# Narrow attentions with spread rows: queries and keys placed by zero-one products in four row groups, instead of copied to per-head stacks by DMA

## The chip, the cores and the metric

The kernel runs on the 8 cores of one Trainium2 chip. Each core takes one sequence of the batch (512 tokens of 128 features) through all eight layers; nothing passes between cores. The metric is the device time in microseconds of the slowest core. A chip has two dies, cores 0 to 3 and 4 to 7. The engines of a core are named as in the profile: PE multiplies matrices (PEld is its loading of the stationary operand), DVE, ACT and POOL work on vectors, SP issues DMAs.

## The reference, cut to what matters

```python
x = x + patch_attention(norm(x))          # 16 heads of 8, within patches of 128 tokens
x = x + product_key_ffn(norm(x))
x = x + wide_attention(norm(x))           # 16 heads of 64
x = x + product_key_ffn(norm(x))
x = x + attention_a(norm(x))              # 16 heads of 8, over all 512 tokens
x = x + linear_ffn(norm(x))
x = x + attention_b(norm(x))              # the same shape, weights interleaved by head
x = x + linear_ffn(norm(x))

def narrow_attention(x):                  # the three attentions with heads of 8
    q, k, v = heads(x @ Wq + bq), heads(x @ Wk + bk), heads(x @ Wv + bv)
    scores = einsum('bhqd,bhkd->bhqk', q, k) * 8 ** -0.5
    return (softmax(scores) @ v) @ Wo + bo

def linear_ffn(x):                        # per core its own W1, W2
    return (x @ W1.T + b1) @ W2.T + b2
```

(Each attention in the original hands its own sequence to `norm`, a layer norm without scale.) All data is float32.

## The kernel before

`build` runs eight stages one after the other: patch, ffn0, wide, ffn1, attn1, lin0, attn2, lin1. Each stage is a block with one instruction stream per engine, held together by semaphores, and ends in a barrier of all engines (line 50). The order within each stream is written out by hand. PSUM is eight banks of 512 floats per partition.

The three narrow attentions share `narrow_attention`. Its tokens are the 512 of the core; `local` (patch only) means that a query tile of 128 sees only its own key tile, otherwise each sees all 512 keys. The steps of a stage:

- **Head of the stage.** DVE and POOL form the normalised tile `xn` (L600, L595); PE transposes it (L435), ACT copies it out (`xnT`, L308), PE projects queries, keys and values (L439 to L443). Queries and keys are split in two float32r parts, `part_a` rounded by ACT (L313) and `part_b`, the rest, by DVE (L358).
- **Stacks.** Two SBUF buffers of 128 rows x 16 heads x 512, `stackQ` and `stackK`, hold for each head the rows that a score product contracts: queries as a, a, b and keys as a, b, a, eight rows each, then zeros, and in row 127 the maximum of the query (stackQ) against -1 (stackK). Six DMAs of 256 KB (L258) and one of 32 KB (L143), all from SP, lay them out after the projections; PE waits for all of them (`rows_in`). The zeros are memsets, done for patch by POOL, DVE and ACT at the kernel's start, and for attn1 and attn2 by POOL in ffn1 (L132).
- **Scores twice.** For each head PE forms the scores without the last row (L464 local, L466), DVE reduces their row maxima (L374, L378), PE transposes the maxima (L473), DVE copies them (L386) and SP puts them into row 127 by a small DMA (L271). Later PE forms the scores again, transposed and with row 127, so that the maximum is subtracted (L486, L489), and ACT takes the exponential (L321). PE's stream alternates a product for a maximum of a head `LEAD` heads ahead (8 in patch, 3 otherwise) with one for the exponential of the current one. Both have three PSUM banks.
- **Values.** With every head from the fifth on, one key tile of the group of four heads before is multiplied by its probabilities (L505, L508): four products of 32 output rows each, one per head. Groups are then transposed back, normalised and projected (L517, L392, L395, L553, L557).

In the hole in which PE waits for the stacks, patch also turns and folds the similarity weights of the first FFN (L668, L672), and attn1 folds the linear FFN's two matrices (L1071 to L1078). In patch, `keep_clock_up` (L450) adds one unused product per head in the leading part.

## Time and profile before

| | |
|---|---|
| median of 3 runs | 609.21 us (605.10 to 610.11) |
| span of the profiled execution, core 3, the slowest of 8 | 604.0 us |
| spans of all cores | 598.4 to 604.0 us |
| PE busy | 425.1 us, 70% |
| DVE busy | 311.5 us, 52% |
| ACT busy | 251.6 us, 42% |
| POOL busy | 156.6 us, 26% |
| DMA moved | 11.48 MB in 18878 packets |

The profiled execution has only its span as a time; the runs' median is 5.2 us above it. The page gives busy time, the granted clock of PE in tenths of full speed, and groups of instructions with what ended the idle time before each. The stages begin at 0, 105.3, 165.3, 313.3, 374.7, 480.1, 488.9 and 593.0 us. A row of the timeline that says x4 covers that many instructions merged; its second number is the time from the first one's start to the last one's end.

### The profile page before, as it was taken

The page shows a single profiled execution, that of the slowest core. Times are in us where ns is not written, and L with a number is a line of the kernel's source. Part 1 is how long each engine was busy: PE and PEld are TensorE (multiplying, and loading weights), DVE is VectorE, ACT ScalarE, POOL GpSimd, SP SyncE. Part 2 cuts the span into 40 slices and gives each one's busy share as a digit, 9 for nine tenths or more (in the row PEclk, how much of TensorE's full clock was granted, in tenths as well). Part 3 has the DMA queues.
Part 4 walks back from the last instruction along what each step waited for, and adds up shares of the span by engine and source line. Part 5 has one row for each costly group of instructions (what it writes and reads, how often), then busy time and mean ns, then how long its engine had stood idle before and what let it go on. Part 6 is the DMA issues. An engine that isn't in the chain of part 4 may idle for free. (4 is left out here: it accounts for less than half of the span.)

```text
span 604.0 us, 6224 instructions; the slowest of 8 cores (598.4 to 604.0 us)
## 1 busy us (share of the span) xinstructions
PE 425.1 (70%) x2132; PEld 259.0 (43%) x2132; DVE 311.5 (52%) x703; ACT 251.6 (42%) x453; POOL 156.6 (26%) x120
## 2 busy tenths in 40 slices
PE   0406987757857899999957687506999560199983
PEld 0306864327834455556533287303454240044522
DVE  7103411699468666665237993205984230098812
ACT  3200232375246777774404670100867120057650
POOL 9600000652030655555516656000000020000001
PEclk9855556679959999999988689755999755599996
DMA  3751000600000000000013000251000005300000
GB/s 87 122 70 16 1 2 0 141 1 2 0 0 1 0 2 0 2 1 2 0 40 27 1 1 1 37 56 14 2 1 2 2 1 63 41 1 2 1 1 17
DMA packets 18878, 11.48 MB, mean 19 GB/s; under 512 B 11024, under 2 KB 15888, under 8 KB 18848
## 3 DMA queue, kind: packets, MB, share of 16 engines
q1 hardware_dynamic: 18176, 9.58, 10.6%
q0 software_dynamic: 672, 1.51, 1.3%
q8 instruction: 17, 0.28, 0.2%
q14 instruction: 13, 0.11, 0.1%
HBM read 5.91 MB, written 0.26 MB: 10 GB/s over the span
## 5 line engine op out<-in xcount | busy, mean ns | idle before, releaser
L378 DVE TENSOR_REDUCE attn_rowmax<-banks 128x1 f32<-128x512 f32 x128 | 80.3, 674 | 61.3 <-PE banks L466 61.3
L321 ACT ACTIVATE attn_probs<-banks 128x512 f32<-128x512 f32 x128 | 70.2, 599 | 93.3 <-PE banks L489 93.0
L466 PE MATMUL banks<-attn_stackK,attn_stackQ 127*128 127x512 f32 x128 | 62.0, 510 | 54.0 <-DMA attn_stackK<-attn_k_b 53.1
L466 PEld LDWEIGHTS banks<-attn_stackK,attn_stackQ 127*128 127x128 f32 x128 | 26.4, 208 | 86.5 <-DMA attn_stackK<-attn_k_b 28.4
L1426 DVE TENSOR_REDUCE wide_rowmax<-banks 128x1 f32<-128x512 f32 x64 | 43.9, 691 | 31.9 <-PE banks L1526 31.5
L592 POOL MEMSET lin_power<- 128x4 f32 x2 | 0.2, 101 | 199.3 <-POOLq L50 199.3
L489 PE MATMUL banks<-attn_stackQ,attn_stackK 128*128 128x512 f32 x128 | 50.7, 411 | 1.1 <-ACT attn_probs L321 0.9
L1359 ACT ACTIVATE wide_probs<-banks 128x512 f32<-128x512 f32 x64 | 36.8, 596 | 31.3 <-PE banks L1555 29.1
L464 PE MATMUL banks<-patch_stackK,patch_stackQ 127*128 127x128 f32 x64 | 17.5, 424 | 27.2 <-DMA patch_stackK<-patch_k_b 27.2
L1305 POOL TENSOR_TENSOR wide_part_sums<-wide_probs 128x512 f32<-128x512 f32 x15 | 19.1, 1274 | 66.4 <-ACT wide_probs L1359 66.4
L321 ACT ACTIVATE patch_probs<-banks 128x512 f32<-128x512 f32 x16 | 9.6, 597 | 61.0 <-PE banks L486 61.0
L1569 PE MATMUL banks<-wide_probs,wide_v 128*64 128x512 f32 x128 | 34.3, 616 | 0.0
L374 DVE TENSOR_REDUCE patch_rowmax<-banks 128x4 f32<-128x512 f32 x16 | 11.1, 692 | 43.0 <-PE banks L464 43.0
L508 PE MATMUL banks<-attn_probs,attn_v_one 128*32 128x512 f32 x256 | 32.9, 602 | 0.0
L995 PE MATMUL banks<-ffn_diag,ffn_gate 128*128 128x128 f32 x256 | 30.1, 276 | 2.3 <-DVE ffn_gate L920 2.3
L794 POOL TENSOR_TENSOR ffn_pair<-ffn_sim 128x2048 f32<-128x2048 f32 x8 | 30.1, 3774 | 5.3 <-ACT ffn_sim L823 5.3
L995 PEld LDWEIGHTS banks<-ffn_diag,ffn_gate 128*128 128x128 f32 x256 | 29.5, 192 | 4.1 <-DVE ffn_gate L920 2.6
L1526 PE MATMUL banks<-wide_k_aa,wide_q_ab 128*128 128x512 f32 x64 | 27.0, 430 | 4.0 <-ACT wide_k_aa L1344 1.5
L912 DVE SCALAR_TENSOR_TENSOR ffn_gate<-ffn_pair,ffn_best,ffn_gate 128x512 f32<-128x512 f32 x32 | 29.3, 972 | 0.0
L489 PEld LDWEIGHTS banks<-attn_stackQ,attn_stackK 128*128 128x128 f32 x128 | 24.1, 192 | 10.5 <-issue 5.0
L464 PEld LDWEIGHTS banks<-patch_stackK,patch_stackQ 127*128 127x128 f32 x64 | 15.4, 330 | 28.5 <-issue 28.5
L1554 PE MATMUL banks<-wide_q_ab,wide_k_aa 128*128 128x512 f32 x64 | 26.3, 411 | 0.5 <-ACT wide_probs L1359 0.5
(252 smaller groups left out, 838.3 us busy)
## 6 DMA issues: line engine op xcount, KB each, us to landing
attn_stackQ<-attn_q_a SPq DMA_DIRECT2D x4, 256.0 KB
attn_stackK<-attn_k_a SPq DMA_DIRECT2D x4, 256.0 KB
patch_stackQ<-patch_q_a SPq DMA_DIRECT2D x2, 256.0 KB
patch_stackK<-patch_k_a SPq DMA_DIRECT2D x2, 256.0 KB
wide_w_q_whole<-in_L_attn_b_kernel_dram SPq DMA_DIRECT2D x1, 512.0 KB, 5.3
wide_w_k_whole<-in_L_attn_b_kernel_dram SPq DMA_DIRECT2D x1, 512.0 KB, 7.1
wide_w_wv<-in_L_attn_b_kernel_dram SPq DMA_DIRECT2D x1, 512.0 KB, 7.2
wide_w_wo<-in_L_attn_b_WO_dram SPq DMA_DIRECT2D x2, 256.0 KB, 5.9
```

What stands on the lines that cost most here:

```text
L321: act.activation(probs[:, head % SLOTS, SEQ * unit:SEQ * (unit + 1)], ps_exp[(UNITS * head + unit) % 3], ACT.Exp, scale=D ** -0.5).then_in ...
L378: dve.tensor_reduce(rowmax[:, slot, col + u:col + u + 1], ps_max[(UNITS * head + u) % 3], AX.X, ALU.max).then_inc(max_done, 1)
L464: last = pe.matmul(bank[:, tile(t)], q[:, tile(t)], k[:, tile(t)], start=True, stop=True)
L466: last = pe.matmul(bank[:], q[:, tile(u)], k, start=True, stop=True)
L489: last = pe.matmul(bank, stackK[:, head, tile(u)], stackQ[:, head, :], start=True, stop=True)
L508: last = pe.matmul(pv_banks[group][32 * j:32 * (j + 1), :], lhs, probs[:, head % SLOTS, SEQ * kt:SEQ * (kt + 1)], start=(kt == 0), stop=(k ...
L794: pool.tensor_tensor(pair[:, n], sim[:, n, 0, :, 0:ROWS].unsqueeze(3) .to_broadcast([P, PK_HEADS, ROWS, KEYS]), sim[:, n, 1].unsqueeze(2). ...
L912: dve.scalar_tensor_tensor(gate[:, b, h, :], pair[:, n, h].rearrange("p a k -> p (a k)"), best[:, n, h, TOP - 1:TOP], gate[:, b, h, :], AL ...
L995: last = pe.matmul(ps_gate[b][:, P * c:P * (c + 1)], gate[:, b, h, P * c:P * (c + 1)], diag[:, b, h, :], start=(h == 0), stop=(h == PK_HEA ...
L1359: act.activation(probs[:, pair % 2, h, SEQ * kt:SEQ * (kt + 1)], ps_exp[j % 2], ACT.Exp, scale=SCALE)\
L1426: dve.tensor_reduce(rowmax[:, pair % 2, unit:unit + 1], ps_max[unit % 2], AX.X, ALU.max)\
L1569: last = pe.matmul(ps_pv[D * j:D * (j + 1), :], v[:, kt, D * head:D * (head + 1)], probs[:, pair % 2, j, SEQ * kt:SEQ * (kt + 1)], start=( ...
```

## The change

The stacks, their memsets and their seven DMAs go. A new class `Spread` holds a zero-one matrix made once from the identity. A head's three groups of eight rows and its maximum row now fit 32 rows, and four heads share a tile of 128 rows: `k_rows` and `q_rows`, four groups each. For each group of four heads PE multiplies 32 rows of `part_a` and of `part_b` by the matrix (two accumulating products of 512 columns, L461), which puts each row where the score product wants it; ACT (and DVE for the first queries) copies the result out of PSUM, adding -1 in the maximum row of the keys. In patch a score product contracts the 32 rows of one head; a step has two heads and alternates products of two heads for the maximum with two for the exponential. In attn1 and attn2 a product contracts 64 rows, two heads, with the other head's queries masked to zero: `q_rows` has two kinds, by parity of the head, and heads run in the order 0, 2, 1, 3 of a group, so that the product for a maximum and the neighbouring one for an exponential use different halves. `LEAD` is 3 steps everywhere, `keep_clock_up` is gone. The value bias is folded into the output bias by one product. The query projection is made in two halves of 256 columns. The folding of weights moves into the stages that use them, ffn0 and lin0.

```diff
 class NarrowWeights:
-        for tile, src in ((self.bv, w["bv"]), (self.bo, w["bo"])):
-            sp.dma_start(tile[:], src.partition_broadcast(P)).then_inc(self.vo_loaded, 16)
+        sp.dma_start(self.bv[:], w["bv"], allow_slow_non_contiguous=True).then_inc(self.vo_loaded, 16)
+        sp.dma_start(self.bo[:], w["bo"].partition_broadcast(P)).then_inc(self.vo_loaded, 16)
...
+class Spread:
+    D = P // HEADS
+    MAX_ROW = 3 * D
+    PARTS = {"q": ((0, 2), (1,)), "k": ((0, 1), (2,))}
...
+    def set_constants(self, pool):
+        pool.memset(self.matrix[:].bitcast(F32), 0.0).then_inc(self.matrix_zero, 1)
+
+    def set_values(self, pool):
+        pool.memset(self.v_one[:], 0.0).then_inc(self.v_zero, 1)
+        pool.wait_ge(self.v_zero, 1)
+        pool.memset(self.v_one[:, :, :, self.D:self.D + 1], 1.0).then_inc(self.v_zero, 1)
...
+    GROUP, LEAD, AHEAD = 4, 3, 2
+    STEPS = HEADS // 2 if local else HEADS
+    UNITS = 2 if local else TILES
+    ORDER = tuple(range(HEADS)) if local else tuple(GROUP * g + j for g in range(GROUPS) for j in (0, 2, 1, 3))
...
         @block.sync
-            def stack(n, part, done, rows):
-                sp.wait_ge(done, 1)
-                for row in rows:
-                    tile = stackQ if n == "q" else stackK
-                    sp.dma_start(tile[D * row:D * (row + 1), :, :].bitcast(F32),
-                                 part[:].bitcast(F32)).then_inc(rows_in, 16)
...
+            for step in range(STEPS):
...
+                sp.wait_ge(misc_free, misc.index(f"max{step}") + 1)
+                sp.dma_start(rows.bitcast(F32), maxT[:, step % 2, :].bitcast(F32)).then_inc(maxrow_in[step % 2], 16)
...
         @block.gpsimd
-                buffers.clear(pool, stackK, slice(14, 16))
-                buffers.clear(pool, stackQ, slice(0, 4))
             norms.pool_part(pool)
-                buffers.clear(pool, stackQ, slice(4, 16))
-                buffers.set_constants(pool)
+            if start is not None:
+                spread.set_values(pool)
...
         @block.vector
-                for n in range(2):
-                    dve.tensor_copy(w[:, n, :].rearrange("p (d h) -> p d h", d=D),
-                                    raw[:, n, :].rearrange("p (h d) -> p d h", d=D)).then_inc(w_ready, 1)
...
         @block.tensor
+            def spread_group(n, group):
+                rows = slice(32 * group, 32 * (group + 1))
+                for part, done in ((part_a, a_done), (part_b, b_done)):
+                    index = 0 if part is part_a else 1
+                    pe.wait_ge(done[n], 1)
+                    last = pe.matmul(ps_spread[n, group], spread.of(n, index)[rows, :], part[n][rows, :],
+                                     start=(index == 0), stop=(index == 1))
+                last.then_inc(spread_full, 1)
...
+            spread_group("k", 0)
+            spread_group("q", 0)
...
+            def operands(step, unit):
+                head = heads_at(step)[unit if local else 0]
+                j = head % GROUP
+                rows = slice(32 * j, 32 * (j + 1)) if local else slice(64 * (j // 2), 64 * (j // 2 + 1))
+                return q_rows[rows, head // GROUP, kind_of(head), :], k_rows[rows, head // GROUP, :]
...
+            def score_pairs(max_step, exp_step):
...
+                for t in range(TILES):
+                    for unit in range(UNITS):
+                        if max_step is not None:
+                            last = scores_for_max(max_step, unit, t)
...
+                        if exp_step is not None:
+                            last = scores_for_exp(exp_step, unit, t)
...
+            def score_units(max_step, exp_step, units):
+                for unit in units:
+                    if max_step is not None:
+                        wait_for_max(max_step, unit)
+                        scores_for_max(max_step, unit).then_inc(max_full, 1)
+                    if exp_step is not None:
+                        wait_for_exp(exp_step, unit)
+                        scores_for_exp(exp_step, unit).then_inc(exp_full, 1)
...
-            pe.wait_ge(rows_in, 16 * 6)
...
-def product_key_ffn(nc, stage, x, ident, banks, weights, constants=None, load_later=None):
+def product_key_ffn(nc, stage, x, ident, banks, weights, fold=False, load_later=None):
...
+            if fold:
+                weights.turn_on_tensor(pe, sets[0], ident)
             pe.wait_ge(weights_in, n_loads * 16)
...
             last.then_inc(xnT_full, 1)
+            if fold:
+                weights.fold_on_tensor(pe, sets[0])
             pe.wait_ge(xnT_done, 1)
...
-def linear_ffn(nc, stage, x, ident, banks, weights, out_dram=None, stored=None):
+def linear_ffn(nc, stage, x, ident, banks, weights, fold=False, out_dram=None, stored=None):
...
+            if fold:
+                weights.tensor_part(pe, fold_banks, ident)
             for t in range(TILES):
                 pe.wait_ge(xn_done, t + 1)
```

How the instructions move, at the places that matter. First PE's stream at the head of patch, from the transposes of `xn` to the first score products, before:

```order
L435 MATMUL banks<-ident,patch_xn 128x128 x4
L439 MATMUL banks<-patch_xnT,patch_w 128x512
L440 MATMUL banks<-patch_xnT,patch_w 128x512
L443 MATMUL banks<-patch_w_raw,patch_xnT 128x128 x4
L668 MATMUL banks<-ident,ffn_w_wq 128x128 x4
L668 MATMUL banks<-ident,ffn_w_keys 128x128 x4
L668 MATMUL banks<-ident,ffn_w_down 128x128 x4
L672 MATMUL banks<-ffn_w_keysT,ffn_w_wqT 128x128 x4
L464 MATMUL banks<-patch_stackK,patch_stackQ 128x128 x4
```

and in the changed kernel:

```order
L441 MATMUL banks<-ident,patch_xn 128x128 x4
L451 MATMUL banks<-patch_xnT,patch_w_raw 128x256 x2
L453 MATMUL banks<-patch_xnT,patch_w_raw 128x512
L466 MATMUL banks<-patch_w_raw,patch_w_bv 128x128
L461 MATMUL banks<-patch_k_a,spread_matrix 128x512
L461 MATMUL banks<-patch_k_b,spread_matrix 128x512
L461 MATMUL banks<-patch_q_a,spread_matrix 128x512
L461 MATMUL banks<-patch_q_b,spread_matrix 128x512
L473 MATMUL banks<-patch_w_raw,patch_xnT 128x128 x4
```

After these stand two more spread groups (four rows of L461) and then the first eight score products (L512); the FFN's folding is gone from here. Second, what SP issues in patch after the loads, before:

```order
L258 DMA patch_stackQ<-patch_q_a 8x16x512 x2
L258 DMA patch_stackK<-patch_k_a 8x16x512 x2
L258 DMA patch_stackQ<-patch_q_b 8x16x512
L258 DMA patch_stackK<-patch_k_b 8x16x512
L143 DMA patch_stackK<-patch_minus_one 1x16x512
L271 DMA patch_stackQ<-patch_maxT 1x16x128 x4
```

where the changed kernel has one kind of DMA left, eight times (behind the last load):

```order
L729 DMA ffn_w_keys<-in_L_ffn_keys_dram 64x64 x8
L263 DMA patch_q_rows<-patch_maxT 2x4x128 x8
L191 UNCONDITIONAL_BRANCH
L856 UNCONDITIONAL_BRANCH
L1283 DMA wide_w_q_whole<-in_L_attn_b_kernel_dram 128x16x64
```

Third, PE's stream at the head of ffn0, which has the folding in the changed kernel (before, it began with the transposes of `ffn_xn`):

```order
L748 MATMUL banks<-ident,ffn_w_wq 128x128 x4
L748 MATMUL banks<-ident,ffn_w_keys 128x128 x4
L748 MATMUL banks<-ident,ffn_w_down 128x128 x4
L1052 MATMUL banks<-ident,ffn_xn 128x128 x4
L754 MATMUL banks<-ffn_w_keysT,ffn_w_wqT 128x128 x4
L1059 MATMUL banks<-ffn_w_w_sim,ffn_xnT 128x512 x2
```

The products by `w_sim` (L1059) now stand behind the folding that makes it.

## Rows read from the trace of the kernel before

**Rows 1.** Time by stretch: us, then each engine's busy time (instructions), granted clock, DMA share, GB/s.

```profile
0.20:50.25 50.05, 8.43 (x36) 5.28 (x36) 13.70 (x19) 9.99 (x10) 23.73 (x32) 0.76 0.51 89
50.25:61.41 11.16, 11.13 (x53) 11.16 (x54) 5.72 (x9) 0.00 (x0) 0.00 (x0) 0.50 0.01 2
61.41:94.60 33.19, 30.87 (x196) 24.37 (x195) 7.47 (x15) 9.94 (x17) 0.00 (x0) 0.50 0.01 1
...
105.34:165.31 59.97, 44.62 (x228) 31.80 (x228) 45.57 (x138) 28.91 (x57) 22.46 (x11) 0.84 0.17 36
...
313.30:374.65 61.35, 45.00 (x228) 32.19 (x228) 47.29 (x138) 28.93 (x57) 38.60 (x16) 0.81 0.12 17
374.65:412.89 38.24, 9.57 (x40) 6.38 (x40) 4.92 (x17) 3.51 (x7) 2.38 (x3) 0.63 0.37 42
412.89:420.26 7.37, 7.33 (x15) 3.66 (x15) 6.53 (x13) 0.00 (x0) 0.00 (x0) 0.50 0.00 0
420.26:431.96 11.70, 11.52 (x42) 6.26 (x43) 11.70 (x23) 9.73 (x18) 0.00 (x0) 0.92 0.01 2
431.96:461.59 29.63, 29.34 (x159) 14.60 (x159) 24.62 (x49) 19.69 (x37) 0.00 (x0) 1.00 0.01 2
...
488.93:526.00 37.07, 6.75 (x20) 3.82 (x20) 4.54 (x16) 2.63 (x5) 2.38 (x3) 0.55 0.37 43
```

**Rows 2.** Who waited for whom: engine, line, releaser, us in total, times, longest.

```profile
PE banks L466 <- DMA attn_stackK<-attn_k_b: 53.1, 2, 28.2
```

**Rows 3.** Timeline of patch's head: start, us, engine, line, operation, count, idle before.

```profile
6.46 7.82 DVE L600 TENSOR_SCALAR patch_xn<-x,patch_mean_var,patch_rstd 128x128 f32<-128x128 f32 x4
6.25 5.28 POOL L132 MEMSET patch_stackQ<- 128x6144 f32 x1
50.28 1.09 PE L464 MATMUL banks<-patch_stackK,patch_stackQ 127*128 127x128 f32 x4 [27.20 <-DMA patch_stackK<-patch_k_b]
```

**Rows 4.** Timeline of attn1's head.

```profile
377.26 1.11 DVE L600 TENSOR_SCALAR attn_xn<-x,attn_mean_var,attn_rstd 128x128 f32<-128x128 f32 x4 [1.20 <-POOL attn_rstd L595]
384.19 0.75 DVE L358 SCALAR_TENSOR_TENSOR attn_k_b<-banks,attn_w_bk,attn_k_a 128x512 fp32r<-128x512 f32 x1 [0.81 <-ACT attn_k_a L313]
386.01 1.16 PE L1075 MATMUL banks<-lin_w_w2T,lin_w_b 128*128 128x128 f32 x8 [0.69 <-ACT lin_w_w2T L1087]
```

**Rows 5.** Timeline of patch's steps.

```profile
64.93 0.97 PEld L486 LDWEIGHTS banks<-patch_stackQ,patch_stackK 128*128 128x128 f32 x4
65.78 0.97 PEld L464 LDWEIGHTS banks<-patch_stackK,patch_stackQ 127*128 127x128 f32 x4
69.64 0.66 PE L505 MATMUL banks<-patch_probs,patch_v_one 128*32 128x128 f32 x8
70.23 1.12 PE L464 MATMUL banks<-patch_stackK,patch_stackQ 127*128 127x128 f32 x4
97.00 1.21 PE L505 MATMUL banks<-patch_probs,patch_v_one 128*32 128x128 f32 x24
```

**Rows 6.** Timeline of attn1's steps, with and without value products.

```profile
425.28 2.46 DVE L378 TENSOR_REDUCE attn_rowmax<-banks 128x1 f32<-128x512 f32 x4
427.87 2.46 DVE L378 TENSOR_REDUCE attn_rowmax<-banks 128x1 f32<-128x512 f32 x4
433.05 1.06 PE L508 MATMUL banks<-attn_probs,attn_v_one 128*32 128x512 f32 x8
434.04 0.50 PE L466 MATMUL banks<-attn_stackK,attn_stackQ 127*128 127x512 f32 x1
437.22 0.50 PE L466 MATMUL banks<-attn_stackK,attn_stackQ 127*128 127x512 f32 x1
```

**Rows 7.** Timeline of ffn0's and ffn1's norms on DVE.

```profile
108.38 1.11 DVE L600 TENSOR_SCALAR ffn_xn<-x,ffn_mean_var,ffn_rstd 128x128 f32<-128x128 f32 x4 [1.24 <-POOL ffn_rstd L595]
315.89 2.83 DVE L600 TENSOR_SCALAR ffn_xn<-x,ffn_mean_var,ffn_rstd 128x128 f32<-128x128 f32 x4 [1.20 <-POOL ffn_rstd L595]
```

544 lines of the change are left out of this document (308 added, 236 removed).

## The prediction

> **What bounds the kernel now.** I read the time by stretch first, then the waits, then the timeline of each stretch that the change touches. Three stretches stand out [rows 1]: 50 us of patch, 38.2 us of attn1 and 37.1 us of attn2 pass before the steady work begins, with PE busy for 8.4, 9.6 and 6.8 us, while the DMA engines carry 0.51, 0.37 and 0.37 of their share. The waits name it: PE's first score product waits 53.1 us in two times for a stack's DMA [rows 2], and 27.2 us in patch [rows 3]. The stacks are the critical path there, about 80 us in all.
>
> Behind the holes the stretches have other limits. In patch's steps PE is busy 30.9 of 33.2 us, at a granted clock of 0.50, the lower level of 1.2 GHz, DVE and ACT under a third [rows 1]. In attn1, without value products, DVE is the limit: four maxima and a copy come back every 2.59 us, 427.87 less 425.28 [rows 6]. With value products PE is: a step takes 3.18 us, 437.22 less 434.04, of which the value round is 0.99 (434.04 less 433.05) [rows 6]; so the eight score products, with a transpose, share 2.19, and I take 0.24 each.
>
> **The change, part by part.**
>
> *Patch, head: 50.3 to 19.5.* DVE finishes `xn` at 14.3 (6.46 + 7.82), because POOL's memset of 5.28 us lies over it [rows 3]. That memset goes, but POOL still clears `v_one` right behind `rstd`. ffn1 shows what this costs: there `xn` takes 2.83 us beside such a memset, in ffn0 1.11 [rows 7]. With `rstd` near 6.1, `xn` ends at 8.9. From there I build on attn1: `xn` done at 378.4, last part of the keys at 384.9 [rows 4], 6.6 us; the projection in halves saves about 1. Then come two spread groups of two products and four value products, a copy of the keys and one of the queries (0.7 each, as ACT's and DVE's passes over 512 columns [rows 4]), and two more spread groups; at the lower clock 5 us. So 10.6 from `xn` to the first score product, at 19.5. Gain 30.7.
>
> *Patch, leading part: 11.2 to 5.5.* Eight heads ahead become six, in three steps; `keep_clock_up` goes. Per head PE spent 1.28 (11.16 over 8.7 heads) on four products and the idle one. Now a step of two heads needs two row maxima of 0.63 (5.72 over 9) [rows 1], so 1.3 each, plus the row's way by DMA. Gain 5.7.
>
> *Patch, steps: 33.2 to 26.* Four score products follow each other at 0.85 (65.78 less 64.93), so 0.21 each; a value round is 0.59 (70.23 less 69.64) [rows 5]. Now a step has 16 products in four row groups and two value rounds. The trace has no product in row groups. Bounds: one after the other, 16 x 0.21 = 3.4; all four abreast, 0.85. The nearest rows are the value products, which use four column groups: 24 take 1.21, so 0.05 each [rows 5], against 0.21 alone, four abreast. But those load 32 columns of weights each and these 128, so I take the middle, two abreast: 1.7 for 16 products. Steps 0 and 1 (with a spread group each) 2.9; 2 to 4: 1.7 + 1.2 + 0.3 = 3.2; 5 to 7, eight products: 2.6; two group outputs 1.4 each: 26. With the bounds 20.4 to 35.7. DVE needs 1.4 and ACT 1.2 per step and are covered. POOL's prefetch DMAs now fall on the small row DMAs of the first steps; I allow them nothing, at most 3 us.
>
> *ffn0, +2.2; ffn1, -1.4.* The folding was hidden under the stacks; that cover is gone. In ffn0 its transposes lie beside the norm. The eight products of L672 and a copy then stand before the first use. The like of them took 1.16 at the high clock [rows 4], so twice that at the low one, plus a copy of 0.6 less the `xnT` copy that runs beside: 2.2. ffn1 loses the memset over `xn`: 60.0 against 61.4 for the same work [rows 1], 1.4 back.
>
> *attn1, 25.1 less.* Head: 38.2 to 14.3, which is 2.6 to the norm's end at 377.3, 1.1 for `xn` and the 10.6 above: gain 23.9. Leading part: DVE is busy 6.5 of 7.4 us [rows 1], unchanged. Steps 0 and 1 give ACT three copies more: +1. Steps 4 to 12 take 29.6 now. With products for maxima and exponentials in different halves of the rows, a pair takes 0.24 instead of 0.48, PE falls to 1 + 1 + 0.3 = 2.3, and DVE's 2.59 is next: 9 x 2.59 + 1.4 for two outputs = 24.7, gain 4.9. But the clock: in the leading part PE streamed with gaps and stood at 0.50; it rose to 0.92 to 1.00 when both kinds of products came without gaps [rows 1]. Pairs abreast leave gaps again, so steps 0 to 3 may stay low, and the first value steps then cost 4.0 instead of 2.6: +2.8 for two of them. In sum 23.9 - 1 + 4.9 - 2.8 = 25.0.
>
> *attn2, 24.4 less*: the same with a hole of 37.6 (first product just behind the 37.07 stretch [rows 1]).
>
> *lin0, +3.* Sixteen small products at the low clock (4 x 1.16 = 4.6 [rows 4]), their transposes and a copy outlast the norm of 3.7 by about 3.
>
> Sum: -43.6 + 2.2 - 1.4 - 25.0 - 24.4 + 3.0 = -89.2. The span of 604.0 becomes 514.8, and since the median of the runs lies 5.2 above it, **520 us**.
>
> A drain between kinds of tiles speaks against this change: in rows, the value round of 0.59 in patch and 0.99 in attn1 already includes two such changes [rows 5, 6]; in patch its eight products alone fill 0.4 of it (8 x 0.05), so a change costs 0.1 at most and two more per step are within the 0.3 that I allow. The Trainium skill says in "TensorEngine Tiling (Array Packing)", Key Properties, that changing the tiling mode, not just the tile, drains the engine. By that the four changes per step cost whatever the drain is, which the rows show to be small. The skill also gives, in "TensorE: Matmul & The Clock Gate", Part 3, a measured 3.07 times for four row tiles of 512 columns; by that, as an estimate, patch's 16 products would take 1.1 us and the sum would be 3 lower.
>
> **The rivals.**
> - *Row groups fully abreast, clock keeps up.* Patch steps 20.4 (-5.6), no clock loss in attn1 and attn2 (-5.6): 508.5. For it: the four column groups. Chance 0.2.
> - *Row groups do not overlap.* Patch steps 35.7 (+9.7) and its leading part +1.5; attn steps back at 29.6, which is 2.1 over 27.5, twice: 535. For it: the loads of 128 columns, as long as 0.97 for four [rows 5], may be what sets 0.21. Chance 0.2.
> - *The clock stays low in attn1 and attn2.* Nine steps at 4.0 (+9.9), three at 3.7 (+3.3), the last value products doubled (+3.8), twice: 554. Against it: at 4.0 PE has no gaps left, and that is when the clock rose. For it: patch stays at 0.50 for 44 us with PE busy [rows 1]. Chance 0.08.
> - *Slower than before: each product in a row group waits for the one before to leave the array.* Alternating row groups on every product, each would cost its own length and load, about 0.6 instead of 0.24. Attn steps grow by 3.4, 2.5 and 1 (9, 4 and 3 of them), less the clock's 2.8: +41 each; patch steps and leading part +60: 662. It outweighs the gain from about 0.45 us per product. Against it: column groups, which alternate too, show none. Chance 0.04.
>
> **How the numbers follow.** The forecast has 0.48. Its own range is 511 to 529 (head of patch, prefetch, folding). The range must leave out 2 in 10: it takes in the first two rivals with a few us around them, 502 to 541, and leaves out the last two. This kernel's measurement can tell about 1% from no change. All cases but the last are faster by over 1%: faster 0.95, same 0.01, slower 0.04.
>
> **What would show it.** The first score product of patch near 20 us and those of attn1 and attn2 14.3 after their stage began; no DMA but the small rows in them; starts of L513 and L520 in a pair close together (abreast) or 0.24 apart; a period of 2.59 between DVE's groups of maxima with value products present; the granted clock in the first steps; ffn0 62 us, ffn1 60, lin0 12. Wrong it would be if the spread copies on ACT delay the first exponentials, if a row DMA lands late behind the prefetch, or if the loads of weights set the pace of patch.

## The result and the profile after

The changed kernel takes 512.4 and 513.1 us in its undisturbed runs, against 605.1 to 610.1 before: a ratio of 0.844, 95% interval 0.839 to 0.849. The median of its four runs is 522.8, because two of them (532.6 and 537.6) had cores of one or both dies at a lower granted clock; the same happened in many runs of the last two groups of experiments, there with the kernel before too (its medians 615 and 629), so those are compared only among kernels that ran side by side, and by stages of cores that show no level of 0.81. The forecast was 520 us, 514.8 for the span; the profiled span is 510.4.

The stages, from one clearing of the norm's `power` on POOL to the next (us, profiled cores):

| stage | before | after | change | predicted |
|---|---|---|---|---|
| patch | 105.3 | 58.6 | -46.7 | -43.6 |
| ffn0 | 60.0 | 58.1 | -1.9 | +2.2 |
| wide | 148.0 | 147.4 | -0.6 | 0 |
| ffn1 | 61.4 | 59.5 | -1.8 | -1.4 |
| attn1 | 105.5 | 82.9 | -22.6 | -25.0 |
| lin0 | 8.8 | 9.8 | +1.0 | +3.0 |
| attn2 | 104.1 | 83.2 | -20.9 | -24.4 |
| lin1 | 11.0 | 10.9 | 0 | 0 |

The sum came out 4.4 us better than forecast, but out of errors of both signs: patch, ffn0 and lin0 did 9 us better, the two attentions 6 us worse. That the total lies so close is in part luck.

Three rows of the table compare two single cores that are not typical. In ffn0 the profiled core before (core 3) took 60.0 us, the other seven 58.3 or 58.4: its clock fell once more than theirs, to 0.62 between 44 and 48 us into the stage. After the change ffn0 takes 58.1 to 58.4 us on all eight, so of the 1.9 us about 0.2 belong to the change. ffn1 took 59.7 us on six cores before and 61.3 or 61.4 on the two with such a late fall of the clock; after, 57.9 on three and 59.5 on the five that have it. Like against like, that is 1.8 us less, but the median of the eight cores moved by 0.2. lin0 took 8.8 or 8.9 us on all cores before and takes 8.5 to 8.8 after on seven; the 9.8 is core 1 alone.

The page after, its lines on PE and on the DMA queues, and the rows by stretch (columns as in [rows 1]):

```profile
PE 423.0 (83%) x2180; PEld 241.0 (47%) x2180; DVE 304.5 (60%) x710; ACT 265.6 (52%) x490; POOL 131.6 (26%) x111
...
DMA packets 14432, 6.52 MB, mean 13 GB/s; under 512 B 9056, under 2 KB 13792, under 8 KB 14400
```

```profile
16.97:24.92 7.95, 6.22 (x36) 4.57 (x36) 4.24 (x8) 3.17 (x5) 7.95 (x14) 0.52 0.71 166
24.92:47.43 22.51, 20.27 (x219) 14.40 (x219) 8.76 (x20) 10.91 (x21) 0.55 (x2) 0.50 0.04 9
...
336.50:344.00 7.50, 7.48 (x15) 3.19 (x14) 4.98 (x9) 2.57 (x4) 0.00 (x0) 0.50 0.00 0
344.00:355.00 11.00, 11.00 (x31) 4.85 (x31) 8.33 (x16) 6.77 (x12) 0.00 (x0) 0.50 0.01 3
355.00:388.00 33.00, 32.17 (x179) 12.01 (x177) 29.99 (x59) 24.87 (x48) 0.00 (x0) 0.84 0.01 2
```

The holes of [rows 1] are closed: patch's scores begin at 16.97 instead of 50.25, and attn1's 13.5 us after the stage's start instead of 38.2. What took their place is in the clock's column: in attn1 the steps that before had 0.92 and 1.00 [rows 1] now stand at 0.50 for 18 us.

Patch's first step with both kinds of scores, on the timeline (start, us, engine, line, operation; in brackets the idle time and who ended it):

```profile
24.92 0.44 PE L512 MATMUL banks<-patch_k_rows,patch_q_rows 32*128 32x128 f32 x1 [1.43 <-DMA patch_q_rows<-patch_maxT]
...
24.92 0.47 PE L519 MATMUL banks<-patch_q_rows,patch_k_rows 32*128 32x128 f32 x1
...
24.93 0.47 PE L519 MATMUL banks<-patch_q_rows,patch_k_rows 32*128 32x128 f32 x1
...
25.16 0.41 PE L512 MATMUL banks<-patch_k_rows,patch_q_rows 32*128 32x128 f32 x1
...
25.63 0.41 PE L519 MATMUL banks<-patch_q_rows,patch_k_rows 32*128 32x128 f32 x1
```

Four products start within 0.01 us, the next four 0.24 to 0.28 later, the last of 16 at 25.63: all four row groups run abreast, one of the rivals. The bracket of the first row is the other news: the small row DMA, issued at 22.14, held PE up until 24.92.

attn1's leading part (first four rows) and its steps with value products (last four):

```profile
339.53 0.79 PE L461 MATMUL banks<-attn_k_a,spread_matrix 32*128 32x512 f32 x1
...
341.50 1.29 DVE L385 TENSOR_REDUCE attn_rowmax<-banks 128x1 f32<-128x512 f32 x2 [1.02 <-PE banks L513]
...
345.25 1.29 DVE L385 TENSOR_REDUCE attn_rowmax<-banks 128x1 f32<-128x512 f32 x2 [1.01 <-PE banks L513]
...
362.33 1.93 PE L580 MATMUL banks<-attn_probs,spread_v_one 128*32 128x512 f32 x8
...
367.25 0.49 PE L513 MATMUL banks<-attn_k_rows,attn_q_rows 64*128 64x512 f32 x1
367.25 0.49 PE L520 MATMUL banks<-attn_q_rows,attn_k_rows 64*128 64x512 f32 x1
...
369.18 2.58 DVE L385 TENSOR_REDUCE attn_rowmax<-banks 128x1 f32<-128x512 f32 x4
...
371.88 2.58 DVE L385 TENSOR_REDUCE attn_rowmax<-banks 128x1 f32<-128x512 f32 x4
```

Pairs start together (367.25 twice), and the period is 2.70 (371.88 less 369.18), near the 2.59 that was forecast and below the 3.18 of [rows 6]. But each late spread group on PE leaves DVE idle for 1.0 us, and the first value round still took 1.93 us, at the lower level, where before it took 1.06 [rows 6].

For what follows I cut attn2 in four: to the first maximum on DVE, to the first exponential on ACT, to the last exponential, to the end. The kernel before, then the changed one:

```profile
488.93:527.40 38.47, 7.57 (x22) 4.54 (x23) 4.54 (x16) 2.63 (x5) 2.38 (x3) 0.54 0.36 41
527.40:534.50 7.10, 6.48 (x15) 2.67 (x14) 7.09 (x14) 0.00 (x0) 0.00 (x0) 0.73 0.00 0
534.50:580.50 46.00, 45.15 (x223) 21.71 (x223) 36.05 (x71) 33.95 (x62) 0.00 (x0) 1.00 0.01 1
580.50:593.00 12.50, 8.57 (x63) 3.53 (x62) 1.78 (x5) 3.86 (x7) 0.01 (x1) 0.99 0.00 0
```

```profile
416.30:431.20 14.90, 11.63 (x34) 7.62 (x35) 4.91 (x18) 6.15 (x11) 2.40 (x3) 0.63 0.00 1
431.20:440.70 9.50, 9.48 (x21) 3.94 (x20) 7.48 (x14) 2.47 (x4) 0.00 (x0) 0.50 0.00 0
440.70:487.00 46.30, 45.24 (x226) 17.46 (x227) 36.32 (x71) 34.43 (x66) 0.00 (x0) 0.82 0.01 1
487.00:499.46 12.46, 8.53 (x63) 3.50 (x61) 1.78 (x5) 3.84 (x7) 0.00 (x0) 1.00 0.01 2
```

The head is 23.6 us shorter, the leading part 2.4 longer, and the steps, whose score products now run two abreast, take 46.3 us as against 46.0. At this clock the row groups gained nothing there; what they are worth at 1.00 shows in the last experiments.

### The profile page after: what moved, and what is told of

Its sections match the earlier page's. It is cut to its first block and busy times, and to the rows that moved or that the text cites. A ratio compares the mean times of both kernels' runs of the same rounds, so it can differ in the third digit from the quotient of the medians.

```text
span 510.4 us, 6416 instructions; the slowest of 8 cores (507.7 to 510.4 us)
## 1 busy us (share of the span) xinstructions
PE 423.0 (83%) x2180; PEld 241.0 (47%) x2180; DVE 304.5 (60%) x710; ACT 265.6 (52%) x490; POOL 131.6 (26%) x111
## 5 line engine op out<-in xcount | busy, mean ns | idle before, releaser
L385 DVE TENSOR_REDUCE attn_rowmax<-banks 128x1 f32<-128x512 f32 x128 | 81.3, 681 | 20.0 <-PE banks L513 19.5
L330 ACT ACTIVATE attn_probs<-banks 128x512 f32<-128x512 f32 x128 | 67.9, 601 | 25.5 <-PE banks L520 25.4
L513 PE MATMUL banks<-attn_k_rows,attn_q_rows 64*128 64x512 f32 x128 | 65.0, 596 | 0.0
L520 PE MATMUL banks<-attn_q_rows,attn_k_rows 64*128 64x512 f32 x128 | 59.9, 549 | 0.9 <-ACT attn_probs L330 0.9
L513 PEld LDWEIGHTS banks<-attn_k_rows,attn_q_rows 64*128 64x128 f32 x128 | 27.5, 246 | 35.1 <-issue 24.3
L580 PE MATMUL banks<-attn_probs,spread_v_one 128*32 128x512 f32 x256 | 34.6, 631 | 0.0
L520 PEld LDWEIGHTS banks<-attn_q_rows,attn_k_rows 64*128 64x128 f32 x128 | 25.3, 223 | 8.4 <-issue 5.0
L1648 PE MATMUL banks<-wide_q_am,wide_k_b 65*128 65x512 f32 x64 | 25.3, 396 | 0.0
L1067 PE MATMUL banks<-ffn_xnT,ffn_w_wg 128*128 128x512 f32 x16 | 11.4, 801 | 12.8 <-DVE ffn_mlp_silu L1020 12.8
L928 ACT ACTIVATE ffn_gate<-ffn_pair,ffn_neg_best 128x512 f32<-128x512 f32 x32 | 20.4, 708 | 0.0
L934 ACT ACTIVATE ffn_diag<-ident,ffn_zinv 128x128 f32<-128x128 f32 x32 | 10.2, 389 | 18.2 <-DVE ffn_zinv L984 18.2
```

What stands on the lines that cost most here:

```text
L330: act.activation(probs[:, slot, first:first + SEQ], ps_exp[(UNITS * step + unit) % 3], ACT.Exp, scale=D ** -0.5).then_inc(exp_done, 1)
L385: dve.tensor_reduce(rowmax[:, step % 2, u:u + 1], bank, AX.X, ALU.max).then_inc(max_done, 1)
L513: return pe.matmul(bank, q[:, tile(unit)], k, start=True, stop=True)
L520: return pe.matmul(bank, k[:, tile(unit)], q, start=True, stop=True)
L580: last = pe.matmul(pv_banks[group][32 * j:32 * (j + 1), :], lhs, probs[:, slot, SEQ * kt:SEQ * (kt + 1)], start=(kt == 0), stop=(kt == TIL ...
```

## The experiments

### Without the stacks' DMAs (the kernel before)

```diff
-            stack("q", part_a["q"], a_done["q"], (0, 1))
...
-            pe.wait_ge(rows_in, 16 * 6)
+            pe.wait_ge(buffers.stack_zero, 2 * HEADS)
+            for n in "qk":
+                pe.wait_ge(b_done[n], 1)
```

> The kernel before, without its six stack DMAs in each narrow attention; the first score product waits for both parts of queries and keys only. The stacks hold zeros, so the scores are not those of the reference. Theory 1 (most of the gain is the stacks' way through the DMA queues): first score product at about 23 us in patch, 13.5 after the start of attn1 and 10.5 after that of attn2, 78 us less in all, span about 526 against 604; then 16 of the 94 us that the change gave belong to the products in row groups and the rest. Rival (the products in row groups, fewer rows and shorter steps carry it): span above 550.

512.1 us, one run; the cores' spans are 505 to 510, those of the changed kernel 508 to 510. I had expected 526. The first score product comes 25 to 28 us earlier in patch than in the kernel before, 24 or 25 in attn1 and 27 in attn2, and these are the 78 us of theory 1. The 16 us that I had not expected are all in patch, behind its hole. From the first maximum to the first exponential it takes 6.2 us instead of 11.2, and from there to the last exponential 22.1 instead of 32.7 (core 1). The granted clock stands at 1.00 there up to 46 us, where the kernel before has 0.50 [rows 1]:

```profile
6.50 7.98 DVE L598 TENSOR_SCALAR patch_xn<-x,patch_mean_var,patch_rstd 128x128 f32<-128x128 f32 x4 [0.21 <-POOL patch_rstd L593]
...
26.00:40.00 14.00, 13.62 (x136) 12.10 (x135) 10.34 (x18) 5.13 (x9) 0.00 (x0) 1.00 0.15 12
```

So the waiting for the DMAs is worth 78 of the 94 us, and the other 16 come with its removal through the clock. Whether the clock was up because the hole was gone or because the stacks held zeros is open: no run has patch's steps at 1.00 with real operands.

Everything else in the change cancels in the total, but not by stage. Patch takes 63.7 to 65.0 us on six of the eight cores (changed: 58.0 to 59.5), attn1 79.8 to 80.9 (81.2 to 83.2) and attn2 76.1 to 76.9 (82.5 to 84.9). So what the change puts in place of the stacks is worth 5 us in patch, costs up to 3 in attn1 (whose head still holds the folding here) and 6 to 8 in attn2. The 5 us in patch are its head: `xn` ends at 14.5 here (first row above) and at 8.9 in the changed kernel, because POOL's memsets for the stacks are gone. Behind the head the two are equal, 28.2 us here at the higher clock and 28.0 in the changed kernel with four row groups at 0.50 (first maximum to last exponential). attn2, cut as above (core 5):

```profile
423.26:433.81 10.55, 7.09 (x22) 4.04 (x23) 4.54 (x17) 2.63 (x5) 2.38 (x3) 0.63 0.00 1
433.81:440.92 7.11, 5.71 (x16) 2.18 (x15) 7.11 (x14) 0.00 (x0) 0.00 (x0) 1.00 0.00 1
440.92:486.80 45.88, 45.06 (x222) 21.62 (x223) 36.04 (x71) 33.95 (x62) 0.00 (x0) 1.00 0.01 1
486.80:499.37 12.57, 8.64 (x64) 3.60 (x62) 1.78 (x5) 3.86 (x7) 0.00 (x1) 1.00 0.00 0
```

Against it the changed kernel loses 4.3 us in the head (spreads and their copies stand on the path) and 2.4 in the leading part, where this one is at 1.00 and the changed one at 0.50. The zeros could be the reason for the clock here too; the last experiments speak to that.

### Maxima four steps ahead: the pairs no longer abreast

```diff
-    GROUP, LEAD, AHEAD = 4, 3, 2
+    GROUP, LEAD, AHEAD = 4, 4, 3
```

> The changed kernel with the row maxima four steps ahead instead of three (the maxima's transposes three instead of two), so the score products for maxima and for exponentials that follow each other use the same row groups. Theory 2 (row groups run abreast, and that carries the steps): the period of attn1's steps with value products goes from 2.70 to 3.2 us, because a pair takes 0.48 instead of 0.24; in patch 16 products take 1.7 instead of 0.85 us, its steps 3 to 4 us more; each attention 3 to 6 us longer, span 518 to 524. Rival (the maxima on DVE set the steps, it does not matter whether pairs overlap): period within 0.1 of 2.70, span within 3 us of 510.

599.8 us. Both theories missed: nobody expected 80 us. In patch it is as theory 2 has it: from the first exponential to the last 23.9 us instead of 20.3 on core 0, 3.6 more for 16 products at two instead of four abreast. In attn1 and attn2 (107 to 124 us) the products of a pair follow each other by 0.43 us, and the clock stays low (products, then two stretches of core 3):

```profile
520.05 0.62 PE L520 MATMUL banks<-attn_q_rows,attn_k_rows 64*128 64x512 f32 x1
520.48 0.62 PE L513 MATMUL banks<-attn_k_rows,attn_q_rows 64*128 64x512 f32 x1
520.90 0.62 PE L520 MATMUL banks<-attn_q_rows,attn_k_rows 64*128 64x512 f32 x1
```

```profile
500.00:520.00 20.00, 20.00 (x55) 9.86 (x56) 11.90 (x21) 10.89 (x19) 0.00 (x0) 0.50 0.00 0
520.00:540.00 20.00, 20.00 (x57) 8.80 (x56) 9.83 (x18) 7.67 (x13) 0.00 (x0) 0.50 0.00 1
```

PE is busy 20.00 of 20.00 us, value products included, and stays at 0.50, a step with value products taking about 6 us. On core 3 the clock rises only when the steps are over, 115 us into attn1; on core 0 it rises 75 us in, in the middle of the same kind of step. The kernel before with the same number of products over 127 rows went to 0.92 and 1.00 as soon as both kinds of scores came [rows 1] (core 3; on most other cores up to 5 us earlier, within the leading part). So pairs that run abreast do matter, in a way the forecast had only in its third rival: what they decide is the clock, or at least when it rises. The edit also adds a fourth step to the leading part, which accounts for 3 of the 25 to 42 us that each attention is longer.

### The maxima's transpose at the end of a step

DVE's copy of the transposed maxima moves to the second half of the step with it.

```diff
                     score_units(max_step, step, (0, 1))
-                if step + AHEAD < STEPS:
-                    max_transpose(step + AHEAD)
                 if not local:
                     score_units(max_step, step, (2, 3))
+                if step + AHEAD < STEPS:
+                    max_transpose(step + AHEAD)
```

> The changed kernel with the transpose of the maxima moved from the middle of a step to its end, beside the value products in attn1 and attn2, so a step has two changes of tile shape less on TensorE; patch is unchanged. Theory 5 (each change costs 0.1 to 0.2 us, only where TensorE is the limit): steps 0 and 1 of attn1 and attn2 0.3 us shorter each, the steps at the full clock unchanged at 2.70, each attention 1 to 2 us shorter, 0.3% in all. Rival (the changes set the period of 2.70): each attention 3 us shorter or more. Other rival (the transposed row comes late for its step): longer.

523.1 us, ratio 0.862 (0.860 to 0.865), attn1 86.5 to 88.5: slower, though each step has two changes of tile shape less. DVE's rows at the full clock:

```profile
372.19 2.48 DVE L385 TENSOR_REDUCE attn_rowmax<-banks 128x1 f32<-128x512 f32 x4 [0.24 <-PE banks L513]
...
375.08 2.48 DVE L385 TENSOR_REDUCE attn_rowmax<-banks 128x1 f32<-128x512 f32 x4 [0.23 <-PE banks L513]
```

The period is 2.89 instead of 2.70, and DVE waits 0.24 in each. In the middle of a step the transpose stands between two pairs while DVE has maxima to do; at the end it stands in a row with the value round, and nothing feeds DVE. Nine such steps make 1.7 of the 4 to 5 us that an attention is longer; where the rest comes from is open, but the clock also rose later, 38 to 44 us into attn1 instead of 35 to 42. The rival of a row that comes late is not seen: no wait for the row's DMA stands among the long ones. The changes of shape are not what a step is short of; theory 5 falls as a way to gain.

### Unused products while the norm runs

```diff
+def warm(pe, bank, ident, products):
+    for n in range(products):
+        pe.matmul(bank, ident[:], ident[:], start=True, stop=True)
...
+                warm(pe, ps_gate[0][:, 0:P], ident, 12)      # ffn1; wide 20, lin1 12, attn1 and attn2 8
```

> The changed kernel with products of the identity, whose result nobody reads, at the start of five stages while TensorE waits for the normed input: 12 in ffn1 and lin1, 20 in wide, 8 in attn1 and attn2. Theory 4 (work ahead of the input raises the granted clock, which is what the folding did in ffn0): ffn1's four similarity products take 1.95 us instead of 3.78 and the stage 2 us less, lin1 0.9 less, wide 1 to 3 less, the heads of attn1 and attn2 1 us less each, 5 to 8 us in all (1 to 1.5%). Rival (the clock does not answer to such products, or ffn0 was fast for another reason): every stage within 0.5 us.

506.7 us, ratio 0.835 (0.832 to 0.837): faster than the changed kernel, whose interval is 0.839 to 0.849. ffn1's similarity products take 1.98 us on core 1 (3.78 in the changed kernel), its stage 56.8 to 58.4 us on seven cores instead of 57.9 or 59.5 (1.1 less for each kind of core), wide 145.9 to 146.8 on six instead of 147.5, lin1 1 less on most. attn2's first three stretches on core 0:

```profile
410.96:422.50 11.54, 9.73 (x50) 6.84 (x51) 4.85 (x17) 5.18 (x10) 2.39 (x3) 1.00 0.01 1
422.50:430.30 7.80, 7.39 (x22) 3.17 (x20) 7.44 (x14) 3.15 (x7) 0.00 (x0) 0.75 0.00 0
430.30:476.50 46.20, 45.15 (x227) 17.44 (x227) 36.26 (x71) 34.45 (x66) 0.00 (x0) 0.82 0.01 1
```

The head gains 3.4 us here (2 to 3 in attn1), more than the 1 I expected. Then the clock falls again within the leading part, and the steps take 46.2 us as before. Theory 4 holds for the clock: work ahead of the input is what made ffn0's first products quick. As in ffn0, the stage gained less than these products did.

### Score products over all 128 rows

```diff
-    KINDS = 1 if local else 2
+    KINDS = 1 if local else GROUP
...
+                if full:
+                    rows = slice(0, P)
```

> The changed kernel with every score product of attn1 and attn2 over all 128 rows: the queries are copied once for each head of a group, the other heads' rows multiplied by 0, so the products give the same scores with the whole height of the array and no row groups. ScalarE makes 15 copies of queries instead of 7 in each. Patch keeps its 32-row products. Theory 6 (a product of 64 rows that runs alone leaves the granted clock at 0.50 however busy TensorE is, one of 128 rows does not, and this costs attn1 and attn2 what the pairs gain): granted clock 1.00 from about 10 us after the start of attn1 and attn2 on, period 2.59 in steps without value products, 3.18 with them, attn1 and attn2 76 to 79 us instead of 82 and 84, span 496 to 500. Rival (the clock fell because of the pauses between changes of tile shape and for DVE, or it was high without the stacks only because the operands were zeros): clock 0.50 up to about step 4, attn1 and attn2 84 us or more.

517.0 us, ratio 0.851 (0.848 to 0.853), attn1 83 to 85, attn2 84 to 86: as long as the changed kernel or longer. Theory 6 was right on the clock once both kinds of scores come, but not in the leading part, and wrong on the sum (attn2, core 0):

```profile
431.30:440.90 9.60, 9.58 (x20) 4.86 (x20) 7.79 (x15) 4.78 (x9) 0.00 (x0) 0.50 0.00 0
440.90:488.70 47.80, 46.06 (x226) 23.50 (x226) 35.93 (x71) 35.63 (x67) 0.00 (x0) 0.97 0.01 2
```

With both kinds of scores the clock goes up at once (0.97 over the steps, 0.82 with pairs), 24 to 27 us into attn1 where the changed kernel's went up 35 to 42 in. But the steps then have the period of 3.18 again, and the leading part is at 0.50 here too, with one product of 128 rows per maximum and the spreads between: full height alone does not raise it. In the kernel before, whose leading part has no spreads, it did rise within that part (0.73 in its second stretch above).

### 128 rows first, pairs from step 4 on

The same edit with `full = exp_step is None or exp_step < PER_GROUP or exp_step > 12`.

> As the kernel with all products over 128 rows, but steps 4 to 12 of attn1 and attn2 (those with value products and both kinds of scores) use 64 rows in pairs as the changed kernel does. Theory 6 with theory 2 (pairs run abreast): the clock is up when the pairs begin and stays up, since a pair fills the array; period 2.70 in steps 5 to 11 instead of 3.18; attn1 and attn2 72 to 75 us, span 490 to 494. Rival (the pairs let the clock fall again): period 2.70 for a few steps, then above 3.5; attn1 and attn2 longer than in the kernel with 128 rows everywhere.

511.1 us, ratio 0.841 (0.839 to 0.843), attn1 79.8 to 81.8, attn2 81.4 to 82.3. The period is 2.70 and the clock stays up, so pairs do not let it fall; but the head (14.5) and the leading part (9.6) are unchanged. Against the kernel with 128 rows everywhere this is about 3 us less per attention. Against the changed kernel it is 1 to 2, where I had expected 8 to 10, and the whole cannot be told from it (0.839 to 0.849).

### The late spreads taken apart

```diff
                     score_units(step, None, (0, 1))
+                    spread_part("kq"[step], 2, 0)
                     score_units(step, None, (2, 3))
+                    spread_part("kq"[step], 2, 1)
-                    spread_group("k", 2)
```

> The changed kernel with the two products of each late spread group of attn1 and attn2 (keys and queries of groups 2 and 3) put behind different pairs of units, and the last one two steps later. Theory 3 (in the leading part and steps 0 and 1 DVE waits 1.0 us each time because the two spread products stand together ahead of the next scores; ScalarE's copies, which stay, cost nothing): these four waits shrink to below 0.4, first exponentials' scores at 8 us instead of 9.5 behind the first scores, steps 0 and 1 at 3 us instead of 3.75, each attention 2 to 4 us less. Rival (at the lower clock TensorE has no slack in these steps): the wait moves, nothing is gained. Other rival (ScalarE's copies cause it): steps 0 and 1 unchanged.

515.0 us, one run, attn1 81.0 to 83.7 and attn2 83.1 to 83.9. DVE's idle times of 1.02 became twice as many of 0.58:

```profile
339.80 1.29 DVE L385 TENSOR_REDUCE attn_rowmax<-banks 128x1 f32<-128x512 f32 x2 [0.58 <-PE banks L520]
...
341.67 1.29 DVE L385 TENSOR_REDUCE attn_rowmax<-banks 128x1 f32<-128x512 f32 x2 [0.58 <-PE banks L520]
```

The rival has it: at the lower level PE has no slack in these steps (7.48 of 7.50 us busy above), and moving its work moves the wait. ScalarE's last copies came a step later, and nothing followed them.

### Every early score product twice

```diff
+                        if twice:
+                            scores_for_max(max_step, unit)
                         scores_for_max(max_step, unit).then_inc(max_full, 1)
```

> The changed kernel with every score product issued twice into the same bank in the leading part and steps 0 to 3 of attn1 and attn2, so TensorE has hardly a pause there. Theory 6 (what counts is how much of the array's height works at a time, not the pauses): in the leading part, where products of 64 rows run one at a time, the clock stays at 0.50 though TensorE never pauses, and each attention is 6 us or more longer than 82 us. Rival (pauses keep the clock down): the clock rises in the leading part, about 10 us earlier than now, and the later steps gain.

525.2 us, attn1 85 to 91, attn2 86 to 90. In the leading part PE had no pause (14.50 of 14.50 us busy on core 0) and stood at 0.50; it rose after both kinds had come, 31 to 45 us into attn1 (33.5 on four cores) instead of 35 to 42. Pauses are not the only reason.

### Both edits together, and with products around the spreads

The first kernel joins the unused products and 128 rows up to step 3. The second adds unused products here:

```diff
+            warm(pe, ps_max[2][:, 0:P], ident, 5)
             pe.wait_ge(weights.vo_loaded, 16 * weights.VO_LOADS)
...
             spread_group("k", 0)
+            warm(pe, ps_max[2][:, 0:P], ident, 2)
             spread_group("q", 0)
+            warm(pe, ps_max[2][:, 0:P], ident, 3)
...
             spread_group("k", 1)
+            warm(pe, ps_max[2][:, 0:P], ident, 3)
             spread_group("q", 1)
+            warm(pe, ps_max[2][:, 0:P], ident, 3)
```

> The changed kernel with the unused products at the start of ffn1, wide, lin1, attn1 and attn2 as in the kernel tried for theory 4, and with score products over 128 rows in the leading part and steps 0 to 3 of attn1 and attn2, 64 rows in pairs from step 4 on. The queries of groups 0 and 1 are kept once for each head (4 copies), those of groups 2 and 3 once for two heads as in the changed kernel. The gains should add: 1.6 us in wide, 1 each in ffn1 and lin1, 1 in the heads of attn1 and attn2; step 4 on at the full clock; attn1 78 and attn2 79 us, span 495 to 498, ratio to the kernel before 0.82. Rival (the head's unused products do nothing once the scores are over 128 rows, or the eight extra copies on ScalarE delay the first exponentials): attn1 80 or more.

> As the kernel with both (unused products, 128 rows first), with 16 more unused 128x128 products between the projections and the first score product of each narrow attention, around the 32-row spreads where TensorE pauses, 24 at patch's start and 6 ahead of patch's first exponential scores. Theory 7 (the clock falls in the spreads, which are short products of 32 rows with pauses; if it is still up when the scores over 128 rows begin, these keep it up though DVE lets only one through per 0.65 us): clock 1.00 through the leading part, which takes 8 us instead of 10, first score 1 us earlier; attn1 and attn2 3 us less each than without them; in patch the steps' products at the higher clock, 3 to 8 us less. Rival (products of real data in the leading part let the clock fall, it stayed up in the kernel without stack DMAs only because the operands were zeros): clock 0.50 in the leading part, each attention longer by the unused products, 1 to 2 us. Rival for patch (products of 32 rows do not hold the clock): patch 1 to 2 us longer.

529.0 and 527.3 us, with the kernel before at 614.9 beside them; all cores of both kernels stood at 0.81 for most of wide and of attn1, so the whole says little (0.861 and 0.859). attn2 had that level only in its head; it takes 80.4 to 80.8 us in the first, 79.4 to 79.7 in the second. In the first the leading part stands at 0.50. In the second (core 0, the cuts as above):

```profile
433.55:450.02 16.47, 15.98 (x80) 12.81 (x81) 4.98 (x17) 6.94 (x13) 2.38 (x3) 0.76 0.01 2
450.02:457.40 7.38, 6.44 (x21) 3.08 (x21) 6.80 (x13) 3.66 (x6) 0.00 (x0) 0.95 0.00 0
```

The leading part is at 0.95 and takes 7.4 us, with real data; the 16 products cost 2.3 us in the head (first maximum at 17.0 instead of 14.7), as much as the leading part gained (7.3 instead of 9.6). Of the 3 us that I had expected 1 came. Patch did not gain (57 to 60 us): its clock was at 0.50 again from 32 us on.

### Fewer of them, and the changed kernel once more

6 products around the spreads, 6 at the start of attn1 and attn2.

> As the kernel with unused products around the spreads, with fewer of them: 6 between the projections and the first score product instead of 16, 6 instead of 8 at the start of attn1 and attn2, 3 instead of 6 ahead of patch's first exponential scores. Theory 7: a few are enough to carry the clock through the spreads; granted clock above 0.80 in the leading part, which keeps its 7.4 us; the first score 2 us earlier than with 16; attn1 and attn2 76 to 78 us, patch 57; time of undisturbed cores 487 to 492, and the whole kernel 2 to 4% below the changed kernel on the same chip. Rival (fewer products are too few to keep the clock): 0.50 in the leading part, which takes 10 us again, attn1 and attn2 80. What can hide it: the level of 0.81 that the kernels of the last call showed on all cores, under which a busier TensorE gains little.

> The changed kernel unaltered, for the comparison on this chip: attn1 82, attn2 84, ratio to the kernel before 0.844 as measured first. If its ratio is 0.86 here, as the two kernels of the last call had, the chip and its level of 0.81 make the difference and not the edits.

530.7 us (528.7 to 534.2, eight runs) against 536.7 (532.6 to 542.4, six runs) for the changed kernel and 628.9 for the kernel before, all on one chip on which most cores had stretches at 0.81: 1.1% less than the changed kernel, for which there is no interval, so that the difference is not shown; I had expected 2 to 4%. Cores 0 and 5 went through both attentions without that level, at 1.00 all through attn1 and from 4 us into attn2 on, in 75.4 and 75.8 us; attn1 of core 0:

```profile
326.23:339.20 12.97, 11.48 (x58) 7.89 (x59) 4.86 (x17) 6.30 (x12) 2.38 (x3) 1.00 0.00 0
339.20:346.40 7.20, 6.26 (x20) 2.54 (x19) 7.17 (x14) 4.18 (x8) 0.00 (x0) 1.00 0.00 0
346.40:389.10 42.70, 41.43 (x226) 17.00 (x227) 36.12 (x71) 34.16 (x65) 0.00 (x0) 1.00 0.01 2
```

1.00 from end to end, a leading part of 7.2 us, steps of 42.7 instead of 46.3. Pairs abreast are worth 3.3 us per attention once the clock is up, against the 46.0 of the kernel before at 1.00. For the attentions it also settles the zeros: with real operands and 128 rows the clock stays at 1.00 through a leading part in which DVE lets one product through per 0.65 us. For patch it does not: there the clock is at 0.50 from 16 us on (core 0). In attn1 of core 4 and attn2 of cores 1 to 4 and 6 the clock fell to 0.50 from about 10 us on, and these take 81.6 to 82.8 us: there the six products were too few to carry it, and the rival holds. The repeat of the changed kernel says the same of the level of 0.81: its wide stage took 160 us there and 147.4 before. Its ratio to the kernel before is 0.853 there (medians), between the 0.844 and the 0.86 of the expectation, so the level weighs on these ratios.

## Why the prediction was right, and where its steps failed

**Head of patch and of the attentions: right.** 19.5 was forecast for patch's first score, 17.0 came; 14.3 for attn1, 13.5 came, and 14.0 in attn2. The term from `xn` to the first score product, 10.6, measured 8.1 in patch and 9.8 in attn1. With the stacks' DMAs alone taken away the 78 us of the holes are gained. `xn` ended at 8.9 as worked out: 2.38 us beside POOL's clearing of `v_one`.

**"Leading part unchanged": failed.** In attn1 it went from 7.1 to 9.5 us (first maximum to first exponential). The step took DVE's 6.5 busy us for the bound and left out two spread groups on PE at the lower clock, 1.15 us each (339.53 and 340.12 above, with a change of shape before and after), in a queue from which DVE is fed. In patch 5.5 was forecast and 7.95 came: the same spreads, and 1.43 us of waiting for a row DMA beside the prefetch (DMA share 0.71). I had put that at "nothing, at most 3" for the steps, and named it among what would make the forecast wrong.

**"Steps 0 and 1 give ACT three copies more": the wrong engine.** They grew by 1.1 us each, but DVE waited for PE's spreads; ACT's copies, the last of them a step later in one experiment, changed nothing.

**Patch's steps, two row groups abreast: failed on the safe side.** Four run abreast: 16 products start within 0.71 us and take about 0.9, near the lower bound of 0.85, and the steps 22.5 instead of 26. The kernel with four heads' products at two abreast is 3.6 us longer, about what the forecast assumed. The estimate from the Trainium skill's factor of 3.07 ("TensorE: Matmul & The Clock Gate", Part 3) was 1.1 us for 16; the trace has 0.9, at the lower clock. I chose the middle because the loads of weights are four times as wide; the trace shows loads in four row groups side by side too (starts at 24.89, 24.92, 24.92 and 24.93).

**attn's steps: mechanism right, sizes off.** The period was to be 2.59 and is 2.70; the steps were to stay at the lower clock first, and did: one value step of 4.4 us at it instead of two of 4.0. In sum the steps of attn2 went from 46.0 to 46.3 where about 1 less was forecast. What the forecast did not see is how close its third rival (clock low throughout, 554) was: one step's difference in the order of the heads' halves, and the whole is at 600.

**ffn0 +2.2: failed, about -0.2** (-1.9 against the profiled core before, of which 1.7 are that core's own). The folding's products raise the clock. These rows are ffn0's and ffn1's four similarity products, the first behind the folding, the second behind nothing:

```profile
64.37 1.95 PE L1059 MATMUL banks<-ffn_w_w_sim,ffn_xnT 128*128 128x512 f32 x4 [0.73 <-ACT ffn_w_w_sim L767]
```

```profile
269.06 3.78 PE L1059 MATMUL banks<-ffn_w_w_sim,ffn_xnT 128*128 128x512 f32 x4 [0.69 <-ACT ffn_xnT L897]
```

In the kernel before, ffn0's four took 3.78 us as well. In the changed one they start 5.8 us into the stage instead of 5.4 and take 1.8 us less. Most of that is lost again further on, where the clock falls twice as before. Uncovered work was charged in full, and what it gives back was charged at nothing. **lin0 +3** failed too: 0 came on seven cores, +1.0 on the profiled one. That the clock is the reason there as well is not shown. **ffn1 -1.4**: -1.8 came on cores of the same kind, as worked out.

**Changes of shape, within the 0.3 allowed.** A product right behind one is recorded with 0.79 us at the lower clock and 0.50 at the full one, its neighbours with 0.62 and 0.39, so each change costs 0.1 to 0.2. That a change costs something agrees with what the Trainium skill says in "TensorEngine Tiling (Array Packing)", Key Properties: changing the tiling mode drains the engine. But taking two changes away from each step made it longer. The rival that ends slower than before (each product waits for the one ahead) is out: pairs start within 0.01 us.

What stays open: why the clock falls between an attention's head and its leading part on some cores and not on others with the same kernel, what made the level of 0.81, and whether the kernel before without its DMAs would have kept the clock up in patch with real operands. POOL's clearing of `v_one` over `xn` (1.3 us in patch) wasn't tried later in the queue.

## What to carry to other kernels

Take the change apart before believing its parts: here the end of the waiting for DMAs gave 78 of the 94 us, the clock that stayed up in patch without it (with zeros as operands) another 16, and what replaced the stacks gave 5 us in patch and lost more in the attentions. Packing products side by side makes PE's work shorter and emptier, so the granted clock has to be read in the stretches behind it; where it fell, a few unused full-size products in an idle stretch (12 in ffn1) were worth 1.1 us of the stage for nothing, and where they did not reach up to the dense work the clock fell again. Compare stages over all cores, not on the slowest one: a single fall of the clock on one core looked like a gain of 1.7 us. When work loses its cover, ask also what it does for the engine that had been idle.

## What the runs showed of the hardware that I had not expected

- Products of 64 rows one behind the other left the granted clock at 0.50 with PE busy 20.00 of 20.00 us, for 62 us from the first score product on core 0, where it then rose among the same products, and for 100 on core 3 (599.8 us in all); before, products of 127 rows in the same places were followed by 0.92 and 1.00.
- The same clock holds at 1.00 through a leading part with PE busy 6.26 of 7.20 us if it comes in at 1.00, and stands at 0.50 with 9.48 of 9.50 if it comes in at 0.50.
- Four products in four row groups start within 0.01 us, rounds of four 0.21 to 0.28 apart, and their weight loads overlap as well.
- Four row groups at 0.50 took patch's leading part and steps in 28.0 us, products of 127 and 128 rows one after the other, at 1.00 up to 46 us, in 28.2.
